# A recommendation tower: one layer's product from fifteen split-part products to five in float32

**Trace summary.** One profiled execution on the slowest core, in us unless ns is written; L12 is line 12 of the kernel. 1 busy time (PEld: TensorE's weight loads), 2 busy tenths in 40 slices (PEclk: granted clock), 3 DMA queues, 4 the chain that ended last, 5 costly groups with the idle time before them and its releaser, 6 DMA issues.

```text
span 580.7 us, 18172 instructions
## 1 busy us (share of the span) xinstructions
PE 518.3 (89%) x7515; PEld 401.5 (69%) x7515; DVE 356.3 (61%) x583; ACT 301.9 (52%) x704; POOL 404.2 (70%) x420
## 2 busy tenths in 40 slices
PE   1587989899898999999879999979899997989987
PEld 0464567677776777767758787767677776777776
DVE  6666678666566665666555676647566663667530
ACT  1346656555455554545444655535555554646542
POOL 5777777777777777777777777777777777777000
PEclk9788999999899998999898999989899998999999
DMA  7521231413223141413214141412223141323120
GB/s 222 175 64 27 65 96 25 96 29 87 38 66 61 30 95 27 99 27 90 36 35 94 28 98 28 98 28 75 51 51 74 28 97 28 90 36 78 22 70 2
DMA packets 51750, 37.23 MB, mean 64 GB/s; under 512 B 32530, under 2 KB 41554, under 8 KB 51410
## 3 DMA queue, kind: packets, MB, share of 16 engines
q1 hardware_dynamic: 38066, 22.38, 14.1%
q0 software_dynamic: 13312, 13.66, 13.0%
q10 hardware_dynamic: 288, 0.01, 0.0%
HBM read 27.09 MB, written 8.92 MB: 62 GB/s over the span
## 4 chain that ended last, share of the span: by engine, by line
POOL 63%; issue 21%; PE 12%; DVE 2%; DMA 1%; ACT 1%; ACTq 0%; DVEq 0%
POOL rows L452 63%; PE head_ps L569 2%; PE u_ps L504 1%; PE head_ps L604 1%; DMA rows<-in_table,idx_all 1%; PE head_ps L543 1%; PE front_ps L480 1%; PE head_ps L547 1%; PE head_ps L544 1%; PE head_ps L660 1%; PE y_ps L521 1%; PE z_ps L532 1%; DMA base_sb<-in_base_c 0%; PE front_ps L472 0%; PE y_ps L557 0%
## 5 line engine op out<-in xcount | busy, mean ns | idle before, releaser
L452 POOL DMA_INDIRECT rows<-in_table,idx_all x416 | 404.0, 971 | 131.6 <-issue 125.6
L944 DVE TENSOR_REDUCE y_sum<-y_sq 128x32 f32<-128x1024 f32 x64 | 78.0, 1219 | 75.7 <-ACT y_sq L759 75.7
L504 PE MATMUL u_ps<-pat,rows_n 128*64 128x192 f32 (+4 forms) x1024 | 87.1, 316 | 7.8 <-DVE rows_n L937 7.2
L504 PEld LDWEIGHTS u_ps<-pat,rows_n 128*64 128x64 f32 x1024 | 73.2, 144 | 20.3 <-DVE rows_n L937 12.0
L951 DVE TENSOR_TENSOR items<-y_ps,y_inv 128x1024 f32<-128x1024 f32 x64 | 78.4, 1224 | 2.2
L472 PEld LDWEIGHTS front_ps<-eye_sb,rows 128*128 128x128 f32 x208 | 22.5, 145 | 78.8 <-DMA rows<-in_table,idx_all 50.1
L742 ACT ACTIVATE row_std<-row_var,eps_sb 128x8 f32<-128x8 f32 (+1 forms) x64 | 19.2, 300 | 109.6 <-DVE row_var L928 100.7
L759 ACT ACTIVATE y_sq<-y_ps 128x1024 f32<-128x1024 f32 x64 | 65.5, 1024 | 16.6 <-PE y_ps L521 16.2
L472 PE MATMUL front_ps<-eye_sb,rows 128*128 128x128 f32 x208 | 38.6, 301 | 30.5 <-DMA rows<-in_table,idx_all 30.2
L521 PE MATMUL y_ps<-u_sb,ws_g 64*128 64x512 f32 x256 | 65.7, 588 | 0.0
L480 PE MATMUL front_ps<-gram,rows_t 128*128 128x128 f32 x416 | 59.8, 284 | 1.3 <-ACT rows_t L736 1.3
(11 more groups left out here) (122 smaller groups left out, 675.9 us busy)
## 6 DMA issues: line engine op xcount, KB each, us to landing
spill<-pair_mem SPq DMA_DIRECT2D x16, 544.0 KB, 3.1
rows<-in_table,idx_all POOLq DMA_INDIRECT x416, 2.5
dense_mem<-in_dense SPq DMA_DIRECT2D x4, 512.0 KB, 4.3
dense_sb<-in_dense SPq DMA_DIRECT2D x32, 64.0 KB
head_mem<-in_wl SPq DMA_DIRECT2D x1, 1280.0 KB
w_sb<-in_w SPq DMA_DIRECT2D x1, 1280.0 KB, 6.7
packed<-spill SPq DMA_DIRECT2D x32, 30.0 KB
packed<-spill SPq DMA_DIRECT2D x16, 54.0 KB
```

The lines of the kernel that those rows point to most:

```text
L452: pool.indirect_dma_start(rows[h][:, t, :], None, table, bass.IndirectOffsetOnAxis(ap=idx_all[:, at:at + 1], axis=0)).then_inc(gathered[h] ...
L504: ins = nc.tensor.matmul(u_ps[64 * x:64 * x + 64, (lo - b0) * PROJ:(hi - b0) * PROJ], rows_n[:, ch * CHUNK_TILES + t, :], pat[:, t, lo - t ...
L944: V.tensor_reduce(out=y_sum[:], in_=y_sq[:], axis=AX, op=ALU.add).then_inc(y_summed, 1)
```

**Starting point.**

- time, median of 3: 580.41 us
- lowest of 3: 580.35 us
- the profiled execution's own time: 582.46 us
- its span: 580.7 us
- granted TensorE clock, mean: 0.968 of full speed
- TensorE busy (products): 518.3 us, 89%
- GpSimd busy: 404.2 us, 70%
- VectorE busy: 356.3 us, 61%
- ScalarE busy: 301.9 us, 52%
- chain that ended last: POOL 63%, issue 21%, PE 12%, DVE 2%, DMA 1%, ACT 1%

**Computes.**

```python
e = jnp.stack([tbl_0[ids[:, 0]], ..., tbl_25[ids[:, 25]]], axis=1)   # 2048 x 26 x 64
...
x = layer_norm(dense_t @ Wd.T, gd, bd)                                # 2048 x 128
y = layer_norm(jnp.einsum('bnd,ed->bne', sparse_t, Ws), gs, bs)
y = jnp.einsum('bne,pn->bep', y, Wsi)
y = layer_norm(y, gsi, bsi)
y = jnp.swapaxes(y, 1, 2)
T = jnp.concatenate([x[:, None, :], y], axis=1)                       # 33 items
Z = jnp.einsum('bnd,bmd->bnm', T, T)
Zflat = Z[:, TRIL_I, TRIL_J]                                          # 528 pairs
out = layer_norm(Zflat @ Wl.T, gl, bl)                                # 512, 384 of them kept
...
h = jnp.concatenate([z, r_dense_t], axis=1)
h = jnp.maximum(h @ W_top1 + b_top1, 0.0)
h = jnp.maximum(h @ W_top2 + b_top2, 0.0)
y = h @ W_top3
```

**Change tried.** o becomes five float32 products per block, one for each step, in place of fifteen of float32r parts. ScalarE's copy no longer rounds to float32r; it only reorders `packed` into `by_steps`. VectorE's low part of it, and the two parts of Wl, are dropped. `keep_warm` runs one float32 product in place of eight of float32r. The store of a block's pairs no longer waits for the reordering of an earlier block; the loads that fill `packed` do. The reordering waits for the o of the block before.

```diff
@@
-WARM = 8
+WARM = 1
@@
-        packed_h = sb("packed_h", [P, STEPS, HALF], f32r)
-        packed_l = sb("packed_l", [P, STEPS, HALF], f32r)
+        by_steps = sb("by_steps", [P, STEPS, HALF])
...
-        wl_h = sb("wl_h", [P, STEPS, MAXD], f32r)
-        wl_l = sb("wl_l", [P, STEPS, MAXD], f32r)
+        wl_sb = sb("wl_sb", [P, STEPS, MAXD])
@@
                 sp.wait_ge(pairs_done, 4 * k + 4)
-                wait(sp, packed_low, 2 * k)
                 store_pairs(sp, k)
+                wait(sp, ordered, 2 * k)
                 sp.wait_ge(spilled, 16 * k + 16)
@@
-                steps = range(STEPS)[pack_parts[piece]]
-                pe.wait_ge(packed_high, 4 * i + (2 * o + piece + 1))
-                for st in steps:
-                    nc.tensor.matmul(o_ps, packed_h[:, st, :], wl_h[:, st, :], start=(st == 0), stop=False)
-                    nc.tensor.matmul(o_ps, packed_h[:, st, :], wl_l[:, st, :], start=False, stop=False)
-                pe.wait_ge(packed_low, 4 * i + (2 * o + piece + 1))
-                for st in steps:
-                    ins = nc.tensor.matmul(o_ps, packed_l[:, st, :], wl_h[:, st, :], start=False,
+                pe.wait_ge(ordered, 4 * i + (2 * o + piece + 1))
+                for st in range(STEPS)[pack_parts[piece]]:
+                    ins = nc.tensor.matmul(o_ps, by_steps[:, st, :], wl_sb[:, st, :], start=(st == 0),
                                            stop=(st == STEPS - 1))
@@
                 for n in range(WARM):
-                    nc.tensor.matmul(y_ps[:, n % 2, :], wl_h[:, 0, 0:P], wl_h[:, 0, :], start=True, stop=True)
+                    nc.tensor.matmul(y_ps[:, n % 2, :], eye_sb[:], w1_sb[:, 0, :], start=True, stop=True)
@@
-            def packed_high_f(i, o, part):
+            def order_f(i, o, part):
 
                 if part == 0:
                     act.wait_ge(repacked, 2 * PACK_DMAS * 16 * i + (o + 1) * PACK_DMAS * 16)
                     act.wait_ge(sum_put, 2 * i + (o + 1))
                 steps = pack_parts[part]
-                nc.scalar.activation(with_groups(packed_h, steps), by_step(packed, steps), ACT.Copy).then_inc(packed_high, 1)
+                if part == 0:
+                    wait(act, o_done, 2 * i + o)
+                nc.scalar.activation(with_groups(by_steps, steps), by_step(packed, steps), ACT.Copy).then_inc(ordered, 1)
@@
-            def packed_low_f(i, o, part):
-                steps = pack_parts[part]
-                dve.wait_ge(packed_high, 4 * i + (2 * o + part + 1))
-                V.tensor_tensor(with_groups(packed_l, steps), by_step(packed, steps),
-                                with_groups(packed_h, steps).bitcast(fp32), ALU.subtract).then_inc(packed_low, 1)
-
@@
-            head_early = {2: [(1, lambda i, o: packed_low_f(i, o, 0))], 3: [(1, lambda i, o: packed_low_f(i, o, 1))]}
+            head_early = {}
```

More of the change, by code:

```diff
@@ L185, in build_program @@
         z_sb, h1_sb, h2_sb = [t.rearrange("p (c n) -> p c n", n=HALF) for t in head_parts[2:5]]
-        wl_sb = head_mem[:, 0:STEPS * MAXD].rearrange("p (s o) -> p s o", s=STEPS)
         gl_sb = sb("gl_sb", [P, Z_CH])
@@ L222, in build_program @@
         wl_pe = sem("wl_pe")
-        wl_act = sem("wl_act")
         x_pe = sem("x_pe")
@@ L254, in build_program @@
         repacked = sem("repacked")
-        packed_high = sem("packed_high")
-        packed_low = sem("packed_low")
+        ordered = sem("ordered")
         sum_put = sem("sum_put")
@@ L577, in dense_wait @@
                     pe.wait_ge(xs_done, X_CHUNKS)
-                    pe.wait_ge(wl_prep, 10)
+                    pe.wait_ge(wl_prep, 8)
             def h1_dense_final():
@@ L776, in sum_put_f @@
             def sum_put_f(i, o):
-                wait(act, packed_low, 4 * i + 2 * o)
+                wait(act, ordered, 4 * i + 2 * o)
                 nc.scalar.activation(packed[ROW_SUM:ROW_SUM + 1, :, LAST, :],
                                      of_block(x_sum[:, bass.ds(i * BODY, BODY)], o), ACT.Copy).then_inc(sum_put, 1)
-            def packed_high_f(i, o, part):
+            def order_f(i, o, part):
                 if part == 0:
@@ L815, in _ @@
             head_early = {1: [(2, lambda i, o: h1_act(i, o, 0)), (2, lambda i, o: h1_act(i, o, 1))],
-                          2: [(2, lambda i, o: h1_act(i, o, 3)), (1, lambda i, o: packed_high_f(i, o, 0))]}
+                          2: [(2, lambda i, o: h1_act(i, o, 3)), (1, lambda i, o: order_f(i, o, 0))]}
             head_late = {0: [(2, z_put)], 1: [(2, lambda i, o: h1_act(i, o, 2))],
-                         2: [(1, lambda i, o: packed_high_f(i, o, 1)), (2, h2_act)],
+                         2: [(1, lambda i, o: order_f(i, o, 1)), (2, h2_act)],
                          3: [(0, sum_put_f), (2, yo_copy), (1, o_square)]}
@@ L839, in prepare_slot @@
                     ins.then_inc(wl_scaled, 1)
[L840 to L846, removed]
             def body(i, par):
@@ L1019, in prepare_slot @@
                                     ALU.mult).then_inc(wl_prep, 1)
[L1020 to L1027, removed]
+                elif t == 5:
+                    dve.wait_ge(wl_pe, 4)
+                    V.tensor_tensor(b1f[:], o_ps[:, 0:4], b1_sb[:], ALU.add).then_inc(wl_prep, 1)
                 elif t == 7:
```

**Effect.** The edit hardly moved the run time (+0.40%).

The changed kernel took 583.68 us (median of 10, 581.73 to 585.87) beside 580.38 us before: a ratio of 1.0040, with a 95% interval of 1.0021 to 1.0058. Measured a second time, on another occasion, it was 584.51 us beside 583.06 us, 1.0025 (1.0009 to 1.0042). So the change costs 1.5 to 2.3 us, within 2%.

The account below looks back on a forecast made before the run. The prediction took gathers (404.0 us on GpSimd), then a TensorE tail from about 515 us, as the bound. Exposed products +1.2 us, last block -0.8 and +0.9, gave +1.3 less a few tenths: 581.2 us, range 578.5 to 584.0.

Parts of the forecast that it names:

- the sum: Whole kernel: +1.2 us exposed products, -0.8 us earlier last o, +0.9 us its longer products; +1.3 us less a few tenths.
- the sum's largest term: Stretch behind the gathers that TensorE sets: one block's products fully exposed and one partly, +1.2 us.
- the forecast of 0.8 us more: Whole kernel: predicted 581.2 us beside 580.38 us before, from +1.3 us less a few tenths.
- Until about 515 us TensorE's longer products hide in its waiting for gathers: Gather stretch: 0.9 us more a block, 12.6 us over 14 blocks, costs nothing within TensorE's 30.2 us of waiting.
- The rival: All blocks: added work falls outside the waiting, all 16 pay 0.9 us, 594.8 us; slower by over 2% given 0.05.
- Five float32 products take 4.4 us, where fifteen of split parts took 3.5: Each block's o: ten records of about 0.44 us replace fifteen products of 0.23 us, 0.9 us more TensorE work.
- Blocks 13 and 14 add 1.2 us on the path: Stretch that TensorE sets, before the last block: one block's products fully exposed, one partly, +1.2 us.
- In the last block o starts 0.8 us earlier behind the shorter warming, and its own 0.9 us eat this: Last block: one warming product left lets o start earlier, -0.8 us, eaten by its products' added 0.9 us.
- VectorE's and ScalarE's savings lie off the path: Whole kernel: work saved on VectorE and ScalarE is off the path; no gain was counted for it.

**Why the prediction was right.**

It said no change, 581.2 us, slightly slower, and the kernel is slightly slower: 583.68 us beside 580.38, and 584.51 beside 583.06 when measured again. The main cause of the measured 1.5 to 2.3 us is one that it did not have: with the change, a packet of TensorE's code falls among the DMA packets of the last block's store, which then lands in 4.76 us and not in 2.69. Of the 2.47 us by which the end of the changed kernel, behind the last transposes of gathered rows, is longer in the second of its two profiles, this store makes 2.07. When such a packet was put upon the store of the kernel before, by nothing but a repeated set of pair products, that kernel lost 1.5 us (ratio 1.0025, 1.0010 to 1.0040), 0.94 of it in the end of its profile. When it was moved off the store of the changed kernel, the store landed in 2.76 us, the end became 1.90 us shorter, and of the loss 0.6 us stayed (1.0011, 0.9994 to 1.0027, which does not exclude none).

So the number was right in part by luck. The upper end of the range, 584.0 us, happened to take in a cause of about 2 us that the sum did not hold, while the sum's largest term, 1.2 us for blocks 13 and 14, measured 0.26. With the store landing in time the forecast of 0.8 us more is close to the measured 0.6.

Point by point:

- *Until about 515 us TensorE's longer products hide in its waiting for gathers.* Right. The gathers took 402.2 us where before had 404.0, and TensorE's waiting for rows went from 30.2 to 22.6 us. The rival, that all 16 blocks pay 0.9 us each, is refuted: that would be 14.4 us, the change costs 1.5 to 2.3, and with one product more in eight blocks, 6.9 us of work, the time did not rise above the changed kernel's.
- *Five float32 products take 4.4 us, where fifteen of split parts took 3.5.* Right: the last o of the second profile took 4.54 us, ten records of about 0.43 us at full clock. The Trainium skill, "FP8 and Floating Point Precision", section "TensorE Precision Notes", states four passes through the array for true float32. Two records of 0.43 us against one of 0.23 for a split part are 3.7 times, near that.
- *Blocks 13 and 14 add 1.2 us on the path.* Over-sized. From the last transposes of gathered rows to the last store's issue the change added 0.26 us: the first piece of block 14's o got 0.3 us longer on the chain (1.72 us, not 1.40), and its second piece stands beside the last unit's normalisation on ScalarE and VectorE, not ahead of it.
- *In the last block o starts 0.8 us earlier behind the shorter warming, and its own 0.9 us eat this.* Right in both terms: in the kernel before, the shorter warming alone gained 1.0 us (0.9983, 0.9968 to 0.9999); in the changed kernel o started 0.89 us earlier after the first reload and took 1.03 us longer.
- *VectorE's and ScalarE's savings lie off the path.* The gathers' pace hardly moved (967 ns each after 971), and what the chain behind the last gathers has of these two engines is work that the change left as it was, but for the reordering itself, 0.42 us in either kernel where it stands in the chain.
- What the sum lacked is the store's landing, +2.07 us. Over the 16 blocks of the kernel before, the stores had taken 2.69 to 3.98 us, and the prediction carried the last one's 2.69 us over without asking what else its DMA engines would do.

In the first profile the late store had a second price: TensorE idled 1.61 us behind the one warming product, the granted clock went to 0.50, and o took 6.20 us, 1.7 us more. In the second profile the idle time was 1.70 us and the clock held; how many of the other executions had the fall isn't known. Three float32 warming products in place of one covered that stretch and the clock held, but the kernel with them was no faster than with one beyond its interval (1.0034): its store was as late, and o began at 565.88 us as in the first profile.

What stays open: the two kernels whose loop was altered, with three products less or with one more in each of eight blocks, came out 1.7 and 2.3 us faster than the kernel before (0.9970 and 0.9961), 3 to 4 us under the changed one. With fewer products the store did land in 2.74 us, which accounts for about 2 us of that, but for nothing beside the kernel before, whose store lands in time too. With one more the only profile, of that kernel's slowest execution, shows a late store (4.84 us), so that its gain comes from the store is not shown, and where it comes from is open. All these profiles also differ ahead of the end: the last gather began between 530.97 and 535.12 us, without a wait that would explain it.

**What to carry to other kernels.**

An engine that waits for another's pace takes added work at little or no cost up to that waiting. In the end of the kernel what stands on the chain is paid, and only that (of 1.2 us expected there, 0.26 came): price a change there, step by step, from the last released buffer. Removing or adding instructions also moves the later code packets; where a chain ends in a store and reload through memory, look in the DMA view whether a packet of the instruction queue falls among the store's, before a difference of one or two microseconds is put down to the change itself. A warming stretch should be as long as the data takes and no longer: behind it the clock may fall (to 0.50, in one of two profiles), and within it the engine is held (about 1 us past the data in the kernel before).

**What the runs showed of the hardware.**

- One code packet of 16 KB, recorded with 0.92 to 1.54 us, delayed a store of 544 KB in 128 packets by 1.2 to 2.3 us. In four of the six profiles with such a delay the next packet of the store begins within 0.02 us of the code packet's end, and the store has landed only with the last of its packets.
- The same idle time of TensorE, 1.6 to 1.7 us, was followed by a granted clock of 0.50 in one execution of the kernel and of 1.00 in another.
- 6.9 us more of TensorE's work, spread over eight blocks, did not lengthen a kernel in which TensorE is busy for 90% of the span.
